# Residuals through identity products and ACT, and the last router on VectorE, in a two-layer attention and expert kernel

## What was changed

- The residual is added on TensorE: a product of the identity with x opens the sum in PSUM, and ACT copies the sum into x. This is so for the first attention of tiles 2 to 7, the first experts of tiles 1 to 7 and the second attention of tiles 0 to 6; VectorE keeps the others.
- The first and second layernorm (k = 0 and 1) of tiles 2 to 7 are applied on ACT as scale * x + bias; GpSimd makes the bias in two small steps (`shift`).
- The value biases come by a product with a row of ones; ACT copies the values out of PSUM.
- x lies in memory so that each partition reads one run; tiles 0 and 1 are loaded alone, tiles 2 to 7 after w1 and the shared weights.
- The clears of brow and warm and some constants change engines between VectorE and GpSimd. The combine rows become a tensor for each batch.
- The small steps of the last tile's second router move from GpSimd to VectorE.
- All engines' lists of steps have a new order.

```diff
@@ sync
-            sp.dma_start(x[:, 0, :], x_d[0]).then_inc(x0_in, 16)
-            sp.dma_start(x[:, 1:, :], x_d[1:].rearrange("t p d -> p t d")).then_inc(x_in, 16)
-            sp.wait_ge(brow_clear, 1)
+            sp.dma_start(x[:, 0, :], x_d[:, 0]).then_inc(x0_in, 16)
+            sp.dma_start(x[:, 1, :], x_d[:, 1]).then_inc(x1_in, 16)
+            sp.wait_ge(consts_set, 1)
             sp.dma_start(brow[0:1], brow_d).then_inc(brow_in, 16)
             sp.dma_start(w1[:], w1_d).then_inc(w13_in, 16)
             sp.dma_start(sw13[:], sw13_d).then_inc(w13_in, 16)
+            sp.dma_start(x[:, 2:, :], x_d[:, 2:]).then_inc(x_in, 16)
...
@@ tensor
             def values0():
                 pe.wait_ge(early_in, 16)
+                pe.wait_ge(brow_in, 16)
...
+                    last = nc.tensor.matmul(pO[0:KEYS, b * D:(b + 1) * D], ones1[:, 0:KEYS], bv0, start=False, stop=True)
...
             def attn0_o(n):
...
+                    if n > 1:
+                        nc.tensor.matmul(batch_bank(n, 3)[:, j * P:(j + 1) * P], ident, x[:, t, :], start=True, stop=False)
...
             def moe0_out(t):
...
-                nc.tensor.matmul(pY[:, 0:D], c0T[:, t, :], b2[:], start=True, stop=False)
+                nc.tensor.matmul(pY[:, 0:D], ident, x[:, t, :], start=True, stop=False)
+                nc.tensor.matmul(pY[:, 0:D], c0T[:, t, :], b2[:], start=False, stop=False)
...
             def project1(t):
                 pe.wait_ge(cxT_act, t + 1)
-                nc.tensor.matmul(pD[:, 128:256], cxT[:], l("wo1"), start=True, stop=True).then_inc(o1_mm, 1)
+                if t < LAST:
+                    pe.wait_ge(x_bo, t + 1)
+                    nc.tensor.matmul(pD[:, 128:256], ident, x[:, t, :], start=True, stop=False)
+                nc.tensor.matmul(pD[:, 128:256], cxT[:], l("wo1"), start=(t == LAST), stop=True).then_inc(o1_mm, 1)
...
@@ vector
-            def add_moe0(t):
-                dve.wait_ge(y0_mm, t + 1)
-                nc.vector.tensor_tensor(x[:, t, :], x[:, t, :], pY[:, 0:D], ALU.add).then_inc(x_moe0, 1)
+            def add_moe0_first():
+                dve.wait_ge(y0_mm, 1)
+                nc.vector.tensor_tensor(x[:, 0, :], x[:, 0, :], pY[:, 0:D], ALU.add).then_inc(x_first, 1)
...
+            def last_pads():
+                dve.wait_ge(r1_max, TILES)
+                nc.vector.memset(gmax1[:, 2:8], TAKEN).then_inc(last_route, 1)
+                nc.vector.tensor_scalar(gneg1[:], gmax1[:, 0:1], -1.0, None, ALU.mult).then_inc(last_route, 1)
+
+            def last_masks():
...
+                nc.vector.tensor_scalar(gmask1[:], grest1[:], TAKEN, None, ALU.is_equal).then_inc(last_route, 1)
...
+            def last_combine():
+                dve.wait_ge(ya_act, LAST)
+                dve.wait_ge(yb_act, LAST)
+                dve.wait_ge(tgr_set, TILES)
+                nc.vector.tensor_scalar(c1[:], tg[:], tgr[:], None, ALU.mult).then_inc(last_route, 1)
...
@@ scalar
+            def normalise(k, t):
+                act.wait_ge(ln_minus[k], 1 if k == 0 else BATCH_OF[t] - 1)
+                nc.scalar.activation(xn0[:, t, :], x[:, t, :], ACT.Identity, bias=lnms[:, k, t:t + 1],
+                                     scale=lnrs[:, k, t:t + 1]).then_inc(ln_act[k], 1)
...
+            def add_moe0(t):
+                act.wait_ge(y0_mm, t + 1)
+                nc.scalar.activation(x[:, t, :], pY[:, 0:D], ACT.Identity).then_inc(x_moe0, 1)
...
+            def add_attn1(t):
+                act.wait_ge(o1_mm, t + 1)
+                nc.scalar.activation(x[:, t, :], pD[:, 128:256], ACT.Identity).then_inc(x_attn1, 1)
...
@@ vector, the list of steps, the start of the search and its end
-            normalise(0, 7)
-            best(0, 0, 2)
-            normalise(1, 2)
-            normalise(1, 3)
-            best(0, 2, 10)
+            best(0, 0, 10)
...
-            add_attn1(7)
+            add_attn1_last()
             stats(3, 7)
             moments(3, 7)
             normalise(3, 7)
             route1_best(7)
+            last_pads()
             route1_rest(7)
+            last_masks()
+            last_twos()
...
```

More of the change, by code:

```diff
@@ L87, in build @@
         wq0 = early[:, EARLY_AT["wq0"][0]:EARLY_AT["wq0"][0] + 128]
-        rows = sb("rows", [128, 3 * D])
-        bv0, bv1, bo = rows[:, 0:D], rows[:, D:2 * D], rows[:, 2 * D:3 * D]
-        brow = sb("brow", [128, NBIAS])
+        bo = sb("bo", [128, D])
+        brow = sb("brow", [128, NBIAS + 2 * D])
+        bv0, bv1 = brow[:, NBIAS:NBIAS + D], brow[:, NBIAS + D:]
         w1 = sb("w1", [D, E * INTER])
@@ L130, in build @@
         c0T = sb("c0T", [128, TILES, P])
-        cb = sb("cb", [128, E, LAST * P])
+        cb = [sb(f"cb{n}", [128, E, P * len(BATCHES[n])]) for n in range(1, len(BATCHES))]
         act0 = sb("act0", [P, E + 1, INTER])
@@ L302, in values1 @@
                 pe.wait_ge(xT_in[1], 1)
+                pe.wait_ge(brow_in, 16)
+                pe.wait_ge(consts_set, 6)
                 for b in range(B):
-                    last = nc.tensor.matmul(pS[0:KEYS, 256 + b * D:256 + (b + 1) * D], ctxT[:, b * KEYS:(b + 1) * KEYS],
-                                            l("wv1"), start=True, stop=True)
+                    values = pS[0:KEYS, 256 + b * D:256 + (b + 1) * D]
+                    nc.tensor.matmul(values, ctxT[:, b * KEYS:(b + 1) * KEYS], l("wv1"), start=True, stop=False)
+                    last = nc.tensor.matmul(values, ones1[:, 0:KEYS], bv1, start=False, stop=True)
                 last.then_inc(v1_mm, 1)
@@ L624, in _ @@
             scores(0, 0)
+            scores(1, 0)
+            scores(2, 0)
             piece_h3(0)
-            scores(1, 0)
+            scores(3, 0)
             piece_h1(1)
             piece_h3(1)
+            turn1(2)
+            route0(2)
+            piece_h1(2)
             piece_h3(2)
[L630 to L634, removed]
             piece_h1(3)
@@ L637, in _ @@
             turn_c0(2)
+            piece_h1(4)
             turn0(3)
-            scores(3, 0)
+            piece_h1(5)
+            piece_h3(3)
             attn0_q(3)
-            piece_h3(4)
             attn0_z(3)
             turn2(1)
+            piece_h3(4)
+            turn_weights(0, 0)
+            queries1(1)
+            attn0_o(3)
+            scores(0, 1)
+            turn_weights(1, 0)
             piece_h3(5)
[L645 to L648, removed]
             scores(1, 1)
-            attn0_o(3)
-            turn_weights(1, 0)
-            piece_h1(5)
+            piece_h3(6)
+            scores(2, 1)
             piece_h1(6)
-            scores(2, 1)
-            piece_h3(6)
+            piece_h1(7)
+            turn1(3)
+            piece_h3(7)
             weigh_values(0, 0)
-            piece_h1(7)
-            piece_h3(7)
             weigh_values(1, 0)
+            piece_h1(8)
+            turn_weights(2, 0)
+            route0(3)
+            scores(3, 1)
             moe0_out(2)
-            scores(3, 1)
-            turn_weights(2, 0)
             turn_weights(3, 0)
-            turn1(3)
-            route0(3)
-            piece_h1(8)
             weigh_values(2, 0)
-            turn2(2)
             weigh_values(3, 0)
@@ L671, in _ @@
             piece_h3(8)
+            turn2(2)
+            turn_c0(3)
             queries1(2)
-            turn_c0(3)
+            turn_cx(0)
             piece_h1(9)
+            project1(0)
             scores(0, 2)
[L676 to L680, removed]
             piece_h1(10)
             scores(1, 2)
+            moe0_out(3)
+            scores(2, 2)
+            scores(3, 2)
+            turn3(0)
@@ L683, in _ @@
+            turn_weights(1, 1)
             weigh_values(0, 1)
-            turn3(0)
             route1(0)
-            scores(2, 2)
             weigh_values(1, 1)
             turn_weights(2, 1)
[L689 to L694, removed]
+            piece_h3(9)
             piece_h3(10)
             counts(0)
+            turn_weights(3, 1)
+            piece_h1(11)
+            hidden(0)
@@ L697, in _ @@
+            piece_h3(11)
+            turn2(3)
+            moe1_a(0)
+            queries1(3)
+            piece_h3(12)
+            piece_h1(12)
             moe1_b(0)
+            scores(0, 3)
+            weigh_values(2, 1)
             weigh_values(3, 1)
-            moe1_a(0)
-            piece_h1(11)
             turn_weights(0, 2)
-            scores(0, 3)
             turn_weights(1, 2)
             scores(1, 3)
-            piece_h3(11)
             turn_cx(1)
-            piece_h1(12)
+            piece_h3(13)
@@ L708, in _ @@
+            piece_h1(13)
+            scores(2, 3)
+            weigh_values(0, 2)
+            turn_weights(2, 2)
             project1(1)
-            piece_h3(12)
-            scores(2, 3)
-            piece_h3(13)
+            moe0_out(4)
             scores(3, 3)
-            weigh_values(0, 2)
-            piece_h1(13)
+            piece_h1(14)
+            turn_weights(3, 2)
             turn3(1)
```

(252 more changed lines are left out.)

923 lines of the change are left out of this document (450 added, 473 removed).

## The program it belongs to

```python
x = x + sigmoid_attention(layernorm(x), ctx)       # k = 0: 32-wide queries and keys, sigmoid(z / sqrt(32)) @ v
x = x + experts0(layernorm(x))                     # k = 1: softmax router, best 2 of 8, gated SiLU experts, one shared
x = x + topk_attention(layernorm(x), ctx)          # k = 2: 16 heads of 8; softmax over the best 32 of 77 scores
x = x + experts1(layernorm(x))                     # k = 3: best 2 of 8 with a capacity; hidden = silu(x @ wg),
                                                   #        sum over experts of weight * (hidden @ w_down[e])
```

## Baseline

| | before |
|---|---|
| median of 3 runs | 252.92 us (252.48 to 253.15) |
| the profiled execution | 253.24 us, span 251.4 us |
| PE busy | 202.4 us (81%) |
| PEld busy | 145.5 us (58%) |
| DVE busy | 218.2 us (87%) |
| ACT busy | 172.1 us (68%) |
| POOL busy | 143.0 us (57%) |
| chain that ended last | DVE 76%, PE 13%, ACT 3%, POOL 3%, DMA 2% |
| first and last unit of the search | from 33.74 us to about 230 us |

### Its profile

One profiled execution on the slowest core, in us unless ns is written; L12 is line 12 of the kernel. 1 busy time (PEld: TensorE's weight loads), 2 busy tenths in 40 slices (PEclk: granted clock), 3 DMA queues, 4 the chain that ended last, 5 costly groups with the idle time before them and its releaser, 6 DMA issues.

```text
span 251.4 us, 5304 instructions
## 1 busy us (share of the span) xinstructions
PE 202.4 (81%) x1105; PEld 145.5 (58%) x1105; DVE 218.2 (87%) x1779; ACT 172.1 (68%) x439; POOL 143.0 (57%) x281
## 2 busy tenths in 40 slices
PE   7699888868588987887989889878767888777871
PEld 4366677546467876455947564755456557436430
DVE  3348499999999999999999999999999999996213
ACT  2117357697487976899898799649586885778251
POOL 6140466058786067787468779872256666246660
PEclk9799979979999999999999999997999999999999
DMA  6900280150000190000000000000000000000000
GB/s 151 363 10 2 58 195 1 45 124 5 0 1 3 41 290 8 4 0 0 4 1 3 0 4 10 10 1 3 1 12 3 13 0 12 0 1 4 10 10 10
DMA packets 6849, 8.90 MB, mean 35 GB/s; under 512 B 393, under 2 KB 5145, under 8 KB 6689
## 3 DMA queue, kind: packets, MB, share of 16 engines
q1 hardware_dynamic: 6242, 7.12, 10.0%
q10 hardware_dynamic: 576, 1.45, 1.8%
HBM read 8.01 MB, written 0.55 MB: 34 GB/s over the span
## 4 chain that ended last, share of the span: by engine, by line
DVE 76%; PE 13%; ACT 3%; POOL 3%; DMA 2%; issue 1%; POOLq 0%; ACTq 0%; DVEq 0%
DVE scores L1021 40%; DVE topr L1016 20%; DVE top L1016 7%; DMA brow<-brow_dram 2%; DVE lnst L923 2%; PE W L278 1%; PE R L429 1%; PE W L377 1%; DVE xn L931 1%; ACT hl L1423 1%; PE pY L400 1%; ACT act L1496 1%; POOL brow L1730 1%; PE pD L557 1%; PE pS L548 1%
## 5 line engine op out<-in xcount | busy, mean ns | idle before, releaser
L1021 DVE MATCH_REPLACE8 scores<-topr,scores 128x77 f32<-128x77 f32 x384 | 82.4, 222 | 0.0
L1016 DVE MAX8 topr<-scores 128x8 f32<-128x77 f32 x384 | 70.5, 224 | 0.0
L1456 ACT ACTIVATE ex<-scores,peak 128x154 f32<-128x154 f32 x128 | 43.2, 413 | 2.4 <-POOL peak L1797 1.0
L499 PEld LDWEIGHTS pO<-v,pT 77*128 77x128 f32 x256 | 32.0, 192 | 5.9 <-issue 2.9
L499 PE MATMUL pO<-v,pT 77*128 77x126 f32 x256 | 33.3, 276 | 1.9 <-ACT pT L1467 1.8
L1021 DVE MATCH_VALUE_LOAD scores<-topr,scores 128x8 f32 x384 | 29.0, 75 | 0.0
L1813 POOL TENSOR_TENSOR pw<-ex 128x308 f32<-128x308 f32 x31 | 25.6, 835 | 5.0 <-ACT ex L1456 4.5
L1021 DVE MATCH_REPLACE8 scores<-top,scores 128x77 f32<-128x77 f32 x128 | 27.5, 222 | 0.0
L468 PE MATMUL pS<-kbd,qT 128*128 128x308 f32 x60 | 22.7, 461 | 2.6 <-ACT scores L1442 2.0
L1016 DVE MAX8 top<-scores 128x8 f32<-128x77 f32 x128 | 23.6, 224 | 0.3 <-ACT scores L1442 0.3
L484 PE MATMUL W<-early,pw 128*77 128x128 f32 x128 | 19.8, 279 | 3.8 <-POOL pw L1813 3.8
(11 more groups left out here) (212 smaller groups left out, 446.8 us busy)
## 6 DMA issues: line engine op xcount, KB each, us to landing
cb<-combine_rows SPq DMA_DIRECT2D x1, 2048.0 KB, 9.0
w<-w_dram SPq DMA_DIRECT2D x2, 512.0 KB, 7.2
wd<-wd_dram SPq DMA_DIRECT2D x1, 1024.0 KB, 12.5
cb<-combine_rows SPq DMA_DIRECT2D x1, 1024.0 KB, 7.9
w<-w_dram ACTq DMA_DIRECT2D x1, 512.0 KB, 8.2
cb<-combine_rows SPq DMA_DIRECT2D x1, 512.0 KB, 10.3
out_dram<-xo SPq DMA_DIRECT2D x8, 64.0 KB, 1.5
late<-late_dram ACTq DMA_DIRECT2D x1, 461.0 KB, 9.6
```

Of the source, the lines that this page charges most:

```text
L499: last = nc.tensor.matmul(pv_out[:, head:head + WIDE, :].rearrange("p h d -> p (h d)"), pT[g % 2][:, h * P:(h + 1) * P], v1[:, row:row + W ...
L1016: nc.vector.max((topr if r else top1)[t % 2][:, h, :], src[:, 1 if r else 0, cols]).then_inc(step, 1)
L1021: nc.vector.match_replace(src[:, 1, cols], in_to_replace=(topr if r else top1)[t % 2][:, h, :], in_values=src[:, 1 if r else 0, cols], imm ...
L1456: last = nc.scalar.activation(ex[g % 2][:, :, cols], sw[t % 2][g][:, :, cols], ACT.Exp, bias=peak[t % 2][:, g * HG + h:g * HG + h + 1])
```

## On the chip

Change in run time: -3.3%.

The changed kernel took 245.63 us (median of 4 runs, 244.03 to 247.77) against 253.03 us (252.48 to 255.65) of the kernel before beside it. The ratio is 0.9667 with a 95% interval of 0.9571 to 0.9762: faster. The profiled executions took 253.24 and 244.03 us, with spans of 251.4 and 241.9 us, so the traces differ by 9.5 us; the medians differ by 7.4 us, since the changed kernel's profiled execution is its fastest one.

A forecast was written before the change was run, and what follows sets the result against it. VectorE's gapless search for the best 32 scores was taken to set the time from about 34 to 230 us. Search, head and tail summed to 6.0 + 2.5 + 2.5 = 11.0 us, giving 242 us, between 237.5 and 247.

The forecast's parts named there:

- tail term: From the last router's pad at 241.64 us to the scaled copies at 245.69 us: of 4.05 us, 2.5 us go.
- The term for the search: VectorE's search, about 34 to 230 us: attention adds, expert adds, normalisations and one wider add leave its queue, 6.0 us.
- The term for the head: Ahead of the search: new order, earlier tile 1 and normalisations leaving VectorE start it 2.5 us earlier; brow stays the bound.
- The strongest way to a slower kernel: ACT gets some 26 more copies; VectorE waits about 1.7 us at seven tiles, 12 us, ending near 254 us; slower 0.05.

## Afterwards

### Why the prediction was right or wrong

The forecast was 242 us, between 237.5 and 247 us, and 245.63 us was measured. The sum of its three terms, 11.0 us, was too large: the medians differ by 7.4 us and the two traces by 9.5 us. Most of the tail term did not come, the head gave 0.7 us more than forecast, and it is the width of the range that took up the rest.

The main cause of the gain is the one that was forecast: steps left VectorE's queue in the one stretch in which VectorE hardly waits. In the kernel before, VectorE was busy for 40.00 of 40 us between 100 and 140 us, and for 195.71 of the 196.04 us from the first to the last unit of the search. Residual adds of 2.0 + 1.9 + 0.7 us and normalisations of 2.6 us left that stretch, 7.2 us together, and it became 5.7 us shorter of the 9.5 us by which the two traces differ. With the adds alone put back, the kernel took 251.94 us and the search was 6.9 us longer; with the normalisations alone put back it took 250.52 us and the search was 2.4 us longer; with both put back, and everything else of the change left in, it took 257.56 us, no faster than the kernel before (ratio 1.0128, 1.0081 to 1.0174). Nothing of the gain is left in the new order without these moves. The two runs with the adds put back lose more than the steps themselves take: their searches hold waits of 1.5 us and, with the normalisations put back too, 4.5 us, both behind stretches in which TensorE's granted clock had fallen (0.66 from 125 to 130 us, and 0.50 from 70 to 75 us), so the price of a step is read from the kernel before and after, 7.2 us moved for 5.7 us gained, and not from them.

- **The term for the search, forecast as 6.0 us, measured as 5.7 us, was right.** It was a sum of the durations of the steps that leave. It left out two normalisations at the very start of the search and half of the wide add (0.67 us, put at 0.3). Against that the steps that stayed cost a little more: the statistics in it 5.0 us in place of 4.5, their aggregation 3.1 in place of 2.7, the value loads of match_replace 39.3 in place of 38.6.

- **The term for the head, forecast as 2.5 us, measured as 3.2 us, was near in size and half right in its cause.** The forecast named the new order and the earlier arrival of tile 1, and took brow's transfer for the bound that stays. In the trace of the changed kernel brow was no link of the chain. Of the other four traces with the new order and the new load, three have TensorE standing for 0.75 to 1.22 us ahead of the values' products, which in its list wait for brow, and one has no such wait; so brow is still close to being the bound. What the forecast did not see is that the load and the order need each other. With the old load in the changed kernel the search began 5.8 us later (250.40 us on the whole). The new load in the kernel before moved the start by 0.5 us and the time not at all (ratio 1.0037, 0.9983 to 1.0091), because VectorE's old list takes the statistics of tiles 2 to 4 early, and these tiles now landed later. A higher clock of TensorE at the start is not the cause by itself: the kernel before had 0.80 from 6 to 10 us and 0.70 from 10 to 13 us, while the same kernel with the new load kept 1.00 there and still began the search at 33.21 us.

- **The term for the tail, forecast as 2.5 us, was wrong: it measured 0.6 us.** The step that failed is the reading that the 4.05 us from the router's first small step to ACT's scaled copies were GpSimd's, so that most of them would go. The copies also wait for the product of the last hidden values with the expert weights, which they scale, and that can be read from TensorE's timeline of the kernel before:

```profile
242.02 1.96 PE L548 MATMUL pS<-wd,hidT 128*128 128x512 f32 x4 [0.56 <-ACT hidT L1483]
```

  The product ends at 243.98 us and the copies start at 245.69 us, so even a router without any cost gave at most 1.7 us. In the changed kernel the product ends at 234.97 us; the count that the experts' capacity is checked against stands behind it in TensorE's list, the small steps on VectorE that need the count follow, and the copies start at 236.14 us, 1.17 us after the product. That is 0.5 us less than the 1.71 us before, which is nearly all of the tail's 0.6 us. And the exponential of the router stands behind the last hidden activation and a table load on ACT. These rows are ACT's timeline of the changed kernel:

```profile
232.48 0.38 ACT L1522 ACTIVATE hidT<-pS 128x256 f32<-128x256 f32 x1 [1.02 <-PE pS L563]
232.88 1.28 ACT L1527 ACT_TABLE_LOAD   x1
234.18 0.27 ACT L1527 ACTIVATE gexp<-pD,gneg 128x8 f32<-128x8 f32 x1
```

  VectorE had the mask by 232.99 us and then stood idle for 1.64 us, until that exponential was there, and the product ended later still. So most of GpSimd's work had run beside TensorE's and ACT's. With the router alone put back on GpSimd the tail was 21.72 us, against 21.01 to 21.04 us in the five traces with it on VectorE: the move is worth 0.7 us, and the whole time did not show it (245.27 us).

- **The strongest way to a slower kernel, an overfull ACT that makes VectorE wait 12 us, did not come.** VectorE was idle for 0.33 us of the search before and for 0.36 us after. ACT took on the copies and normalisations, but its busy time rose only from 172.1 to 174.5 us (in the search from 150.7 to 152.0 us), and between 100 and 140 us it fell from 35.35 to 31.19 us. The new order has four table loads of 1.283 us fewer. The Trainium skill, in "Perfetto Trace Analysis", section "Optimizing Scalar/DVE Operations", says that it may make sense to offload work to the scalar engine if VectorE is saturated; the traces agree here, since the same adds cost 1.9 us as seven steps on VectorE and 1.9 us as seven copies on ACT, but only VectorE's lay on the path.

What stays open: whether the moves alone, in the old order, would have given the 5.7 us. That was not tried. The run with both moves undone shows that the new order without them gives nothing.

### What to carry to other kernels

Where one in-order engine has no idle time for most of the span, a step in its queue costs about its own duration (7.2 us of steps left, 5.7 us were gained), and it can cost more when another engine's work hangs on it: four normalisations put back in a row held TensorE up for 2.29 us, its clock fell, and VectorE then waited 4.5 us for its products. Price the move by the rows of that stretch, and count what the engine that takes the work frees elsewhere, such as table loads. Before a router or any other small chain is priced by the time from its first step to its user, look at everything else that this user waits for; the smallest gap bounds the gain. Here a load in smaller pieces was worth something only together with lists that ask for the pieces in the order in which they come.

### What the runs showed of the hardware

- **TensorE's clock followed a gap.** In the changed kernel with the old load of x, TensorE was busy for 1.06 us between 6 and 10 us, and its granted clock then was 0.83 from 10 to 13 us and 0.60 from 13 to 16 us. Pairs of products that took 0.22 us at full clock took 0.43 us, the level of 1.2 GHz in place of 2.4 GHz. Of the 5.8 us by which the search began later, 4.2 us were the late tile and 1.6 us these slow products. The kernel before had the same (1.52 of 4 us busy at 0.80, then 0.70 from 10 to 13 us). The same came behind gaps in mid-kernel: with the adds back on VectorE TensorE stood idle for 1.24 us until 123.00 us, and its clock was 0.50 from 126 to 128 us; with the layernorms back as well it stood idle for 2.29 us for four normalisations, its clock was 0.50 from 70 to 75 us, and VectorE then waited 4.5 us for its products. But a gap does not always cost the clock: the changed kernel stood idle for 1.20 us at the same product at which the run with the adds back stood for 1.24 us, and kept 1.00. And the kernel before with the new load of x was busy for 1.88 us between 6 and 10 us and for 1.31 us of the next 3, and kept 1.00 throughout; how such pairs differ was not found.

- **A normalisation on VectorE can take much longer beside GpSimd.** Alone it took 0.34 us. In the kernel before, two of them took 2.42 us:

```profile
28.83 0.34 DVE L931 TENSOR_SCALAR xn<-x,lnmv,lnrs 128x128 f32<-128x128 f32 x1
29.62 2.42 DVE L931 TENSOR_SCALAR xn<-x,lnmv,lnrs 128x128 f32<-128x128 f32 x2 [0.45 <-POOL lnrs L1748]
```

  while GpSimd ran without a gap, in the same stretch:

```profile
29.55 0.70 POOL L1739 TENSOR_TENSOR kbd<-k,late 128x308 f32<-128x308 f32 x1
30.22 0.40 POOL L1765 TENSOR_SCALAR th<-th 77x256 f32<-77x256 f32 x1
30.60 1.36 POOL L1739 TENSOR_TENSOR kbd<-k,late 128x308 f32<-128x308 f32 x2
```

  The second normalisation, 1.78 us long, ended at 32.04 us, just behind GpSimd's products at 31.96 us. The Trainium skill, "SBUF — State Buffer", section "SBUF: two separate sides", describes an exclusive lock on a port pair that the two engines share, held for a whole instruction, for those VectorE instructions that use both ports. The trace agrees in its outcome, with one difference: the normalisation outlasted three GpSimd instructions and not one. No run here shows whether the lock is the cause. On ACT the same normalisation took 0.48 us each time (0.477 to 0.517 us over twelve).
